# DLRM tower on one core: ten one-hot tables instead of eleven, a new order of steps, and the last tile's MLP in two halves

## What was changed

`N_ONEHOT` goes from 11 to 10, so a table of 1,250 rows moves from the one-hot products to the gathered features: sixteen features, four full groups for each tile, 64 gathers instead of 60. Eight tables are passed whole and two in halves, of which one now has 1,000 rows. The list of steps is new. For the last tile, z is stored and loaded back in two halves of 16 samples of each quarter of the partitions; layers one and two run once for each half of 64 samples, into banks of their own (`h1_last`, `h2_last`); layer three runs once for the whole tile. The products of a half have the same weights as those of a full tile, with 64 moving columns instead of 128.

```diff
-N_ONEHOT = 11
+N_ONEHOT = 10
 SCHEDULE = """
-    onehot onehot dense onehot group onehot group onehot group onehot group onehot group
-    onehot group onehot group front back group front
-    gram gram gram back gram gram gram back gram gram back group
-    gram gram gram gram group mlpd gram gram gram gram group group
-    gram mlpz gram mlpz gram mlpz gram mlpz gram mlp2 gram mlp2 gram mlp2 gram mlp2 group mlpd mlp3
-    mlpz mlpz group mlpz mlpz mlp2 mlp2 mlp2 mlp2 group mlpd mlp3 mlpz mlpz group
-    gram mlpz gram mlpz gram mlp2 gram mlp2 gram gram gram gram mlp2 mlp2 mlpd mlp3
-    mlpz mlpz mlpz mlpz mlp2 mlp2 mlp2 mlp2 mlp3
+    onehot onehot dense onehot group onehot group onehot group onehot group onehot onehot
+    group group front back group front
+    gram gram gram back gram gram group gram back gram gram back
+    gram gram gram gram group mlpd gram gram gram gram group
+    mlpz mlpz group mlpz mlpz mlp2 mlp2 mlp2 mlp2 group mlpd mlp3
+    gram gram gram mlpz gram gram mlpz gram mlpz gram gram mlpz group mlp2 mlp2 mlp2 mlp2 mlp3 mlpd group
+    mlpz mlpz group mlpz group
+    gram mlpz gram mlp2 gram gram lastd gram mlp2 gram mlp2 gram gram mlp2 lastd mlp3
+    lastz lastz lastz lastz last2 last2 last2 last2
+    lastz lastz lastz lastz last2 last2 last2 last2 mlp3
 """
...
+            for half in range(HALVES):
+                sp.wait_ge(s_z, HALVES * LAST + half + 1)
+                sp.dma_start(z_last[half], z[:, LAST % 2, :, GH * half:GH * (half + 1)]
+                             ).then_inc(s_store_last[half], 16)
+                sp.wait_ge(s_store_last[half], 16)
+                sp.dma_start(zt_last[0:ZP, half].rearrange("p q c g -> p q (c g)"), last_rows(half)
+                             ).then_inc(s_zt_last[half], 16)
...
+                elif s[0] == "lastd":
+                    half = s[1]
+                    if half == 0:
+                        pe.wait_ge(s_h1, LAST)
+                        pe.wait_ge(s_h1d, LAST)
+                    for m in range(N1):
+                        o = h1_last[half][m // 2][:, (m % 2) * P:(m % 2) * P + HP]
+                        nc.tensor.matmul(o, w1d_sb[:, m * P:(m + 1) * P],
+                                         in_half(cols[:, 0, LAST * P:TILES * P], half),
+                                         start=(m % 2 == 0), stop=False, skip_group_check=True)
+                elif s[0] == "lastz":
+                    _, half, m = s
+                    if m == 0:
+                        pe.wait_ge(s_zt_last[half], 16)
+                    o = h1_last[half][m // 2][:, (m % 2) * P:(m % 2) * P + HP]
+                    for c in range(ZC):
+                        k = ZP + 1 if c == 0 else ZP
+                        last = nc.tensor.matmul(o, w1z_sb[0:k, c, m * P:(m + 1) * P],
+                                                zt_last[0:k, half, :, c, :], start=False,
+                                                stop=(c == ZC - 1), skip_group_check=True)
...
+                elif s[0] == "last2":
+                    _, half, c = s
...
+                    for m in range(N2):
+                        last = nc.tensor.matmul(h2_last[half][m][:, 0:HP], w2_sb[:, c, m * P:(m + 1) * P],
+                                                h1[:, c, HP * half:HP * (half + 1)],
+                                                start=(c == 0), stop=(c == N1 - 1))
```

More of the change, by code:

```diff
@@ L29 @@
 HALVES = 2
+LAST = TILES - 1
+HP = P // HALVES
 GH = QG // HALVES
@@ L82, in partner, with build @@
     return k if k < i <= k + SLOTS else k + SLOTS
-def build(nc, dense, ids, ids_rows, tables, consts, pick, w1z, w1d, b1, w2, b2, w3, z_dram, out):
+def build(nc, dense, ids, ids_rows, tables, consts, pick, w1z, w1d, b1, w2, b2, w3, z_dram, z_last, out):
     f32, f32r, i32, f16 = mybir.dt.float32, mybir.dt.float32r, mybir.dt.int32, mybir.dt.float16
@@ L95, in build @@
         of = {"dense": (), "group": divmod(n, len(GROUPS)), "gram": divmod(n, SUBS), "front": (SPLIT + n,),
-              "back": (SPLIT + n // 2, n % 2), "mlpz": divmod(n, N1), "mlp2": divmod(n, N1)}
+              "back": (SPLIT + n // 2, n % 2), "mlpz": divmod(n, N1), "mlp2": divmod(n, N1), "lastz": divmod(n, N1), "last2": divmod(n, N1)}
         steps.append((kind, *of.get(kind, (n,))))
@@ L134, in build @@
         z = sb("z", [P, 2, SLOTS, QG])
+        zt_last = sb("zt_last", [P, HALVES, QUADS, ZC, GH])
         zt = sb("zt", [P, 2, QUADS, ZC, QG])
@@ L176, in build @@
         s_store = [sem(f"s_store{i}") for i in range(2)]
+        s_store_last = [sem(f"s_store_last{i}") for i in range(HALVES)]
+        s_zt_last = [sem(f"s_zt_last{i}") for i in range(HALVES)]
         s_zt = [sem(f"s_zt{i}") for i in range(2)]
@@ L252, in pair_rows, with last_rows, in_half @@
             return rows.rearrange("q (p c) g -> p q (c g)", c=ZC)
+        def last_rows(half):
+            rows = z_last[half].rearrange("(q i) k g -> q (i k) g", q=QUADS)[:, 0:NPAIR]
+            return rows.rearrange("q (p c) g -> p q (c g)", c=ZC)
+        def in_half(ap, half):
+            return ap.rearrange("p (q h g) -> p h q g", q=QUADS, h=HALVES)[:, half]
+        h1_last = [h1_ps, ring]
+        h2_last = [h2_ps, gram]
         block = ctx.enter_context(nc.Block())
@@ L284, in _ @@
             sp.wait_ge(s_ones, 1)
-            for t in range(TILES):
+            for t in range(LAST):
                 sp.wait_ge(s_z, HALVES * (t + 1))
@@ L455, in _ @@
                             last.then_inc(s_h2m, 1)
+                elif s[0] == "lastd":
[18 more added lines that the diff above has]
+                                                stop=(c == ZC - 1), skip_group_check=True)
+                    if m % 2:
+                        last.then_inc(s_h1m, 1)
+                elif s[0] == "last2":
+                    _, half, c = s
+                    if c == 0:
+                        if half == 0:
+                            pe.wait_ge(s_h2, LAST)
+                            pe.wait_ge(s_h2d, LAST)
+                            pe.wait_ge(s_y, LAST)
+                        else:
+                            pe.wait_ge(s_z, HALVES * TILES)
+                        pe.wait_ge(s_h1, LAST + half + 1)
+                    if c == N1 // 2:
+                        pe.wait_ge(s_h1d, LAST + half + 1)
+                    for m in range(N2):
+                        last = nc.tensor.matmul(h2_last[half][m][:, 0:HP], w2_sb[:, c, m * P:(m + 1) * P],
+                                                h1[:, c, HP * half:HP * (half + 1)],
+                                                start=(c == 0), stop=(c == N1 - 1))
+                        if c == N1 - 1:
+                            last.then_inc(s_h2m, 1)
@@ L456, in _ @@
                 else:
                     t = s[1]
+                    done = t + 1 if t < LAST else LAST + HALVES
                     for m in range(N2):
-                        pe.wait_ge(*((s_h2, t + 1) if m == 0 else (s_h2d, t + 1)))
+                        pe.wait_ge(*((s_h2, done) if m == 0 else (s_h2d, done)))
                         last = nc.tensor.matmul(h2_ps[0][:, P:P + 1], h2[:, m, :], w3_sb[:, m:m + 1],
@@ L542, in _ @@
                                          bias=b2_sb[:, 0:1]).then_inc(s_h2, 1)
+                elif s[0] == "lastz" and s[2] == 1:
+                    half = s[1]
+                    act.wait_ge(s_h1m, 2 * (LAST + half) + 1)
+                    act.wait_ge(s_h2m, N2 * LAST)
+                    nc.scalar.activation(h1[:, 0:2, HP * half:HP * (half + 1)],
+                                         h1_last[half][0][:, 0:2 * P].rearrange("p (m b) -> p m b", b=P)[:, :, 0:HP],
+                                         ACT.Relu).then_inc(s_h1, 1)
+                elif s[0] == "last2" and s[2] == N1 - 1:
+                    half = s[1]
+                    act.wait_ge(s_h2m, N2 * (LAST + half) + 1)
+                    act.wait_ge(s_ym, LAST)
+                    nc.scalar.activation(in_half(h2[:, 0, :], half),
+                                         h2_last[half][0][:, 0:HP].rearrange("p (q g) -> p q g", q=QUADS),
+                                         ACT.Relu, bias=b2_sb[:, 0:1]).then_inc(s_h2, 1)
         @block.vector
@@ L550, in _ @@
             nc.vector.tensor_copy(ids_f16[0:N_ONEHOT, :], ids_row[:]).then_inc(s_id16, 1)
+            nc.vector.memset(zt_last[96:P], 1.0)
             nc.vector.memset(zt[96:P], 1.0).then_inc(s_ones, 1)
@@ L623, in _ @@
                                             ALU.add, ALU.max).then_inc(s_h2d, 1)
+                elif s[0] == "lastz" and s[2] == N1 - 1:
+                    half = s[1]
+                    dve.wait_ge(s_h1m, 2 * (LAST + half) + 2)
+                    dve.wait_ge(s_h2m, N2 * LAST)
+                    nc.vector.tensor_scalar(h1[:, 2:4, HP * half:HP * (half + 1)],
+                                            h1_last[half][1][:, 0:2 * P].rearrange("p (m b) -> p m b", b=P)[:, :, 0:HP],
```

(9 more changed lines are left out.)

## The program it belongs to

```python
e = stack([tbl_f[ids[:, f]] for f in range(26)], axis=1)      # 512 x 26 x 128
combined = concatenate([dense[:, None, :], e], axis=1)        # 512 x 27 x 128
inter = einsum('bfd,bgd->bfg', combined, combined)
z = inter[:, iu, ju]                                          # the 351 pairs above the diagonal
h = concatenate([z, dense], axis=1)                           # 512 x 479
h = maximum(h @ W_top1 + b_top1, 0)                           # 512 x 512
h = maximum(h @ W_top2 + b_top2, 0)                           # 512 x 256
y = h @ W_top3                                                # 512 x 1
```

## The kernel as it stood

| | |
|---|---|
| time, median of three | 120.66 us |
| profiled execution | 118.96 us, its span 116.9 us |
| TensorE matmul busy | 106.2 us (91%) |
| TensorE weight loads | 87.9 us (75%) |
| VectorE, ScalarE, GpSimd busy | 59.0, 57.3, 62.3 us |
| chain of waits on TensorE | 86% of the span |
| on DMA | 6% |
| TensorE's longest wait | 3.6 us, pair part of layer one, for the load of z |
| granted TensorE clock, 100 to 110 us | 0.88 |

### One profiled run, no edit

How to read it: one execution, slowest core, us unless ns; L and a number is a source line. 1 busy time by engine, 2 the same in 40 slices (tenths; PEclk the granted TensorE clock), 3 DMA queues, 4 the chain that set the end, 5 groups by cost and what they waited for, 6 DMA issues and landing times.

```text
span 116.9 us, 3617 instructions
## 1 busy us (share of the span) xinstructions
PE 106.2 (91%) x1541; PEld 87.9 (75%) x1541; DVE 59.0 (50%) x141; ACT 57.3 (49%) x89; POOL 62.3 (53%) x64
## 2 busy tenths in 40 slices
PE   5899999999999999999989977999999989961992
PEld 2167777778768768798879966888999968961991
DVE  4388995898898897995033033022401101540011
ACT  2598999999999999895010323010222220010100
POOL 0777777777777777777677677677300000000000
PEclk9999999999999999999999999999999999998599
DMA  2999887366889999521222352352122000022000
GB/s 76 226 264 247 205 230 202 80 212 186 196 258 241 205 240 226 148 51 45 49 56 63 122 123 58 123 122 58 50 78 57 6 0 6 0 79 62 0 0 1
DMA packets 7997, 13.58 MB, mean 116 GB/s; under 512 B 3973, under 2 KB 5125, under 8 KB 7982
## 3 DMA queue, kind: packets, MB, share of 16 engines
q1 hardware_dynamic: 5872, 9.29, 30.4%
q0 software_dynamic: 1920, 3.94, 13.7%
q10 hardware_dynamic: 190, 0.14, 0.5%
HBM read 12.50 MB, written 0.85 MB: 114 GB/s over the span
## 4 chain that ended last, share of the span: by engine, by line
PE 86%; DMA 6%; ACT 3%; DVE 1%; issue 1%; ACTq 1%; DVEq 0%
PE ring L330 23%; PE gram L409 15%; PE h_ps L330 15%; PE h_ps L434 12%; PE h_ps L452 6%; PE h_ps L316 4%; PE ring L387 4%; PE h_ps L387 3%; PE h_ps L425 2%; DMA pick_sb<-pick 2%; DMA zt<-z_dram 2%; ACT cols L528 2%; PE ring L351 2%; DMA z_dram<-z 2%; PE h_ps L460 1%
## 5 line engine op out<-in xcount | busy, mean ns | idle before, releaser
L303 POOL DMA_INDIRECT emb<-tbl,ids_sb x60 | 62.1, 1034 | 20.5 <-issue 18.0
L576 DVE TENSOR_SCALAR onehot<-ids_near 125x512 fp32r<-125x512 f32 x70 | 26.4, 434 | 4.3 <-ACT ids_near L479 4.2
L409 PE MATMUL gram<-cols 128*27 128x27 f32 x1024 | 18.3, 226 | 2.1 <-ACT cols L528 1.8
L409 PEld LDWEIGHTS gram<-cols 128*27 128x27 f32 x1024 | 16.1, 150 | 4.8 <-ACT cols L528 2.5
L330 PE MATMUL ring<-onehot,table_hi 125*128 125x512 f32 (+1 forms) x70 | 19.5, 369 | 0.0
L434 PE MATMUL h_ps<-zt,w1z_sb 117*128 117x128 f32 (+1 forms) x96 | 14.7, 305 | 3.6 <-DMA zt<-z_dram 3.6
L330 PE MATMUL ring<-onehot,table_lo 125*128 125x512 f32 (+1 forms) x70 | 17.6, 344 | 0.0
L434 PEld LDWEIGHTS h_ps<-zt,w1z_sb 117*128 117x128 f32 (+1 forms) x96 | 13.0, 212 | 4.0 <-DMA zt<-z_dram 3.7
L604 DVE COPY z<-gram 128x208 f32<-128x208 f32 x8 | 3.0, 375 | 25.5 <-PE gram L409 25.5
L563 DVE TENSOR_TENSOR table_lo<-table,table_hi 125x512 fp32r<-125x512 f32 (+1 forms) x22 | 15.5, 703 | 0.5 <-ACT table_hi L511 0.5
L490 ACT ACTIVATE distance<-ids_near,const_sb 125x512 f32<-125x512 f32 x22 | 14.6, 717 | 0.0
(11 more groups left out here) (39 smaller groups left out, 94.9 us busy)
## 6 DMA issues: line engine op xcount, KB each, us to landing
table<-tbl SPq DMA_DIRECT2D x8, 448.0 KB
table<-tbl SPq DMA_DIRECT2D x2, 560.0 KB
emb<-tbl,ids_sb POOLq DMA_INDIRECT x60, 5.3
z_dram<-z SPq DMA_DIRECT2D x4, 208.0 KB
w1z_sb<-w1z SPq DMA_DIRECT2D x1, 702.0 KB
zt<-z_dram SPq DMA_DIRECT2D x4, 175.5 KB
w_sb<-w SPq DMA_DIRECT2D x1, 512.0 KB
table<-tbl SPq DMA_DIRECT2D x2, 224.0 KB
```

The lines of the kernel that those rows point to most:

```text
L303: nc.gpsimd.indirect_dma_start(emb[:, t, n, :], None, tables[f], bass.IndirectOffsetOnAxis(ap=ids_sb[:, t, f:f + 1], axis=0),).then_inc(s_ ...
L409: last = nc.tensor.matmul(gram[half][32 * q:32 * q + NF, NF * h:NF * (h + 1)], x, x, start=True, stop=True, tile_position=(0, 32 * q))
L576: last = nc.vector.tensor_scalar(onehot[:, h % OHB, c, :], ids_near[:, j % TB, :], float(row), None, ALU.is_equal)
```

## Timing with the edit

Faster: a run takes 3.7% less time than it did.

The changed kernel's executions fall apart in two groups by the clock that TensorE was granted. Where it kept its clock (mean 0.991 to 0.997) it took 115.68 to 115.88 us against 120.63 us before (119.41 to 121.34): ratio 0.963, interval 0.954 to 0.972. Where the clock fell (mean 0.918 and 0.931) it took 123.76 and 122.73 us, slower than before. The median of all four timed together is 119.31 us, a number that no execution came near: none lay between 115.9 and 121.5 us. The profile shown is of the execution of 123.76 us, so its first 100 us say what the change did to the stages before, and its end shows the fallen clock.

A forecast was written before the change was run, and what follows sets the result against it. TensorE was taken to bound the kernel almost to the end. Stages 4.7 us earlier, part given back before the last Gram, and halves filling the tail's hole gave a span near 115.5 instead of 116.9 us: 119.2 us, range 117.3 to 121.2.

The forecast's parts named there:

- first stages 4.7 us earlier: Stages before the first Gram: one table and its id spread less, some transposes more, so they end about 4.7 us earlier.
- part is given back before the last Gram: Up to the last Gram: waits and 1.6 us of extra work put its end near 100.5 instead of 101.95 us.
- The feared waits: TensorE before the last Gram: 0 to 1 us for gathers, about another 1 us for steps closer to what feeds them.
- a half costs nearly a full tile: Last tile's layers: weight loading sets the price, so 64 samples cost nearly a full tile, 2.9 and 1.9 us.
- the 1.93 us it was compared with: Last tile's z store: 1.93 us in the hole of store and load that the first half's z was to fill.
- TensorE, no longer idle, should not drop its clock: Tail: clock kept; layer one's pair part took 4.42 us before against twice 1.45 us at full clock.
- The forecast's rival: Tail: half store 5 us, TensorE idles, clock falls, doubled weight loading paid in full: about 122.9 us; slower by over 1%, chance 0.13.

The follow-up runs named there:

- the repeated run: The changed kernel once more with no edit, against the kernel before: 121.52, 124.22, 124.98 and 125.16 us.

## Looking back

### Why the prediction had the direction and missed the size

The forecast was 119.2 us, in the range 117.3 to 121.2. Where TensorE kept its clock the change took 115.7 to 115.9 us, 0.963 of before; where it lost it, 121.5 to 125.2. Neither lies in the range. That the median of the first four executions, 119.31 us, falls on the forecast is luck: it lies between two executions of each kind, and the cause of the forecast's 119.2 us was another.

**The main cause of the gain is the table that TensorE no longer passes; the halves add nothing.** With ten tables and the new order, but the last tile whole, the kernel took 116.33 us (114.99 to 117.97) against 120.63: 0.964, where the full change has 0.963 with its clock kept. With the halves alone, on eleven tables and the old order, it took 127.16 us, 1.0625 of before. The profiles of before and of the ten-table kernel without halves place the gain: VectorE's copy of the last Gram half started at 102.02 us before and at 98.06 us there, 4.0 us earlier, although the first table's products ended 0.6 us later in that execution. The first Gram began 44.1 us after the end of those products in the old kernel and 39.3 us after it with ten tables: 4.8 us less. In that stretch stands one pass of a table over all samples less, 3.67 us, and its id spread, 0.36 us, and one group of transposes (0.4 to 0.6 us) has moved behind the first Gram. From the first Gram to the copy the new order gains nothing, 46.2 us before and 46.4 us there. No run changed the order alone, so that the table and not the order makes the gain is read from these rows and not shown by a run of its own.

**The step "first stages 4.7 us earlier" was about right.** In the profile after, the first Gram began at 51.47 us, in that of before at 55.81: 4.3 us. Counted from the end of the first table's products, which came 0.4 us later in the profile after, it is 4.7 us.

**The step that failed in the sum is "part is given back before the last Gram".** The prediction gave back 0 to 1 us of waiting for the gathers, about 1 us of waiting for steps that stand closer to what feeds them, and 1.6 us of extra work, and so moved the last Gram from 101.95 less 4.7 to 100.5 us: 3.2 us given back. About 1.5 us came back: from the first Gram to the last copy it took 46.2 us before and 47.7 us after. That is the extra work, 1.0 us for the dense step of the first half and 0.6 us for a layer-two step. The feared waits did not add up to anything: the four more gathers were never waited for (the last group's transposes ran at 89.5 us with no wait), and a new wait of 1.2 us for tile 2's z was made up by shorter ones for copied columns, so that TensorE waited 2.8 us in this part where it had waited 2.9 us. This term is why the span was 113.9 to 114.0 us and not 115.5.

**The step "a half costs nearly a full tile" was right.** At full clock the pair part of layer one took 2.89 us for 64 columns, 2.94 us when each product moved 128 columns, and 2.94 us for a whole tile. So the halves double the price of the last tile's layers, and what they hide is worth less than that. Measured from the copy of the last Gram half to the end of the span, at full clock: 13.5 us for a whole tile (the old kernel with filler in its wait: 116.2 less 102.70) and 15.4 us for halves (the changed kernel with filler: 116.5 less 101.14). The old kernel with its fallen clock needs 14.9 us, the ten-table kernel without halves 15.9. Halves at full clock are thus a draw with a whole tile that pays for the fall, and 1.9 us worse than one that doesn't. They cost ahead of the copy as well: from the first Gram to the copy it took 47.7 us with the halves and 46.4 us without, mostly the first half's dense step. So ten tables, a whole last tile and extra products in its wait look like the best of these kernels, by an estimate about 113.4 us (98.06 and 13.5 us, and the 1.8 us between span and time); that kernel was not run.

**The half store was dearer than the 1.93 us it was compared with.** Half the bytes, in runs of 64 bytes, took 3.14 to 3.18 us in every profile; the last tile's whole store took 1.93 to 2.20 us. The Trainium skill, page "DMA: Bandwidth & Descriptors", section "Specifications", asks for at least 512 bytes a transfer for the full rate. These numbers point the same way, and the packets under 512 bytes rose from 4,006 with the last tile whole to 7,831 with the halves. No kernel changed that length alone. The load of a half took 1.91 to 3.16 us, that of a whole last tile 2.47 to 2.59 us, so it was mostly no quicker either.

**The other step that failed is "TensorE, no longer idle, should not drop its clock".** It still idled, 0.7 and 1.3 us in the two profiles, and dropped its clock in six of nine executions of the changed kernel. In the two of them that were profiled it never came back: 1.2 GHz for the last 17 to 20 us of the span, with TensorE busy until about 2 us before the end. A half's layer one then takes 5.12 us instead of 2.7 to 2.9 and its layer two 3.41 instead of 1.79, so the tail is 22.9 us instead of 15.4 and the kernel is slower than before. What the runs tell of the cause: with five 512-column products in the short wait ahead of the halves the clock held in five of five; with 128 columns a product instead of 64 and the wait left as it was, it held in three of four and was off only briefly in the fourth (mean 0.985). By these counts, which are small and were taken at another time than those of the changed kernel, the clock was lost where both were there, the wait and narrow products behind it. Why an execution with both sometimes keeps the clock is open; the changed kernel was never profiled in such an execution.

The forecast's rival had this in it, a slow half store and a falling clock, at 122.9 us. That is what six of nine executions did, at 121.5 to 125.2 us; the store was not 5 us but 3.2, and the clock fell for 17 to 20 us, where the old kernel's fall had cost it 1.5 us.

**The base was off as well, and by as much as the sum, and both the same way.** The sum was made on the profiled execution of before, a span of 116.9 us, and its 1.4 us were taken from the median of 120.66 us, whose span was 1.7 us longer (118.6 us for an execution of 120.63). The profiled one was among the quickest: its first table's products took 4.14 us, where the same products took 5.13 in the profile of the old kernel with filler, and the mean clock of the old kernel's executions ran from 0.968 to 0.986. Of the 3.4 us between 119.2 and 115.8, 1.7 are this base, 1.5 the span, forecast at 115.5 us and measured at 113.9 to 114.0, and the rest the difference of time and span, 1.8 us here and 2.0 to 2.1 in the old kernel.

**What the clock is worth in the old kernel** was not seen as a rival to the change: with products added in its last wait, and nothing else changed, it took 118.14 us (118.03 to 118.42), 2.5 us less than the median of the old kernel beside it. The ten-table kernel without halves lost its clock for a while in each execution (mean 0.970 to 0.985), as the old one does, so its 0.964 is not owed to the clock. In the full change at full clock, the kept clock about pays for the second set of layers.

### What to carry to other kernels

Before cutting a tail in halves to hide a transfer, see from a narrow product's row whether TensorE is paid by column or by weight load: here the half's price was 0.98 of the whole's (2.89 against 2.94 us). Price what the wait costs in clock as well, and try the cheap remedy first: extra products in the wait gave 0.985 in the old kernel, with a spread of 0.4 us over four executions. List the mean granted clock of every execution beside its time before taking one median as the base of a sum.

### What was not expected of the hardware

- TensorE's clock can stay down under full load. In the profile of the repeated run it was 0.50 from 105 us to the end, with TensorE busy 5.10 of 5.10 us and 3.50 of 3.50 us in two of the stretches, all in products of 64 columns. With 128-column products it came back: 0.50 in 104 to 108 us and 1.00 from 110 us, in the ten-table kernel without halves. The Trainium skill, page "TensorE: Matmul & The Clock Gate", section "What's actually happening", says that activity releases the throttle, by how busy TensorE has been. The second case agrees; the first does not: there TensorE was busy for 16.0 of 16.0 us, and the clock fell and stayed down.
- The clock also fell under load: 1.00 through a wait of 1.29 us, then down about 1.6 us into 64-column products. In the eleven-table kernel with halves it was 1.00 for the first 2.1 us of such products and 0.61 in the microsecond behind, with TensorE busy throughout, after a wait of 0.75 us.
- Moving 128 columns instead of 64 cost 0.05 us over 24 instructions (2.94 against 2.89 us), and the clock held in that profile.
